# Maxima in bf16, and products with V gathered into fewer stretches

**Profile.** How to read it: one execution, slowest core, us unless ns; L and a number is a source line. 1 busy time by engine, 2 the same in 40 slices (tenths; PEclk the granted TensorE clock), 3 DMA queues, 4 the chain that set the end, 5 groups by cost and what they waited for, 6 DMA issues and landing times.

```text
span 109.9 us, 2057 instructions; the slowest of 8 cores (109.0 to 109.9 us)
## 1 busy us (share of the span) xinstructions
PE 97.8 (89%) x730; PEld 54.7 (50%) x730; DVE 71.8 (65%) x229; ACT 58.5 (53%) x112; POOL 33.5 (30%) x87
## 2 busy tenths in 40 slices
PE   5999898879995999799999999999898889999910
PEld 2358453529884573334546435533263436647900
DVE  0463389398898819999869947900058880799480
ACT  2221633393884459900049745938693575558181
POOL 3079121810001280000005503605455218592000
PEclk9999999999999999999999999999999999999998
DMA  1999999999400006826720612500000000000003
GB/s 41 200 283 322 283 328 349 352 343 340 178 0 6 0 3 213 172 85 169 141 42 10 173 33 66 160 0 2 0 0 6 0 0 0 0 0 0 6 0 95
DMA packets 4801, 12.09 MB, mean 110 GB/s; under 512 B 781, under 2 KB 3063, under 8 KB 4535
## 3 DMA queue, kind: packets, MB, share of 16 engines
q1 hardware_dynamic: 4485, 11.82, 37.2%
q10 hardware_dynamic: 306, 0.14, 0.5%
HBM read 10.61 MB, written 1.31 MB: 108 GB/s over the span
## 4 chain that ended last, share of the span: by engine, by line
PE 65%; DVE 16%; ACT 12%; issue 3%; POOL 1%; ACTq 0%; DVEq 0%
PE banks L610 61%; DVE mx L1255 4%; ACT probs L556 4%; PE banks L725 2%; DVE x L1077 2%; DVE st L1036 2%; DVE prod L1085 2%; PE banks L635 1%; ACT wdnT L491 1%; DVE xn L1114 1%; DVE mv L1042 1%; ACT logs L447 1%; ACT x L604 1%; ACT probs L494 1%; DVE part L1100 1%
## 5 line engine op out<-in xcount | busy, mean ns | idle before, releaser
L1255 DVE TENSOR_REDUCE mx<-banks 128x1 f32<-128x512 f32 (+3 forms) x44 | 25.2, 635 | 4.0 <-PE banks L610 3.5
L556 ACT ACTIVATE probs<-banks 128x1024 f32<-128x1024 f32 x20 | 19.8, 1022 | 13.9 <-PE banks L610 13.5
L610 PE MATMUL banks<-idle 128*128 128x512 bf16 x80 | 24.0, 414 | 1.5 <-DVE idle L1141 1.2
L399 POOL TENSOR_SCALAR_AFFINE_SELECT probs<-probs 128x256 f32<-128x256 f32 (+1 forms) x21 | 8.8, 441 | 28.7 <-ACT probs L556 28.3
L610 PE MATMUL banks<-k_in_group,q_in_place 128*128 128x512 bf16 (+3 forms) x64 | 16.4, 303 | 0.8 <-DVE mx L1255 0.4
L610 PE MATMUL banks<-Q,K 73*128 73x384 bf16 (+2 forms) x64 | 13.6, 301 | 0.2 <-issue 0.2
L610 PEld LDWEIGHTS banks<-idle 128*128 128x128 bf16 x80 | 7.8, 103 | 9.6 <-issue 1.6
L610 PE MATMUL banks<-probs,V 128*32 128x256 f32 (+3 forms) x144 | 11.1, 410 | 0.6 <-POOL probs L399 0.5
L610 PE MATMUL banks<-causal,ident 128*128 128x128 bf16 (+1 forms) x52 | 11.6, 231 | 0.0
L610 PEld LDWEIGHTS banks<-k_in_group,q_in_place 128*128 128x128 bf16 x64 | 5.6, 97 | 7.8 <-DVE mx L1255 5.2
L610 PE MATMUL banks<-xT,p 128*128 128x256 f32 (+2 forms) x24 | 9.3, 509 | 0.1
(11 more groups left out here) (150 smaller groups left out, 154.0 us busy)
## 6 DMA issues: line engine op xcount, KB each, us to landing
TW1T<-in_TW1T SPq DMA_DIRECT2D x1, 2048.0 KB, 19.7
TW2T<-in_TW2T SPq DMA_DIRECT2D x1, 2048.0 KB, 23.9
p<-in_p SPq DMA_DIRECT2D x2, 704.0 KB, 10.0
Q<-q_parts SPq DMA_DIRECT2D x12, 96.0 KB
K<-k_parts SPq DMA_DIRECT2D x12, 96.0 KB
p<-in_p SPq DMA_DIRECT2D x1, 828.0 KB, 12.4
k_parts<-qkp SPq DMA_DIRECT2D x2, 256.0 KB, 3.6
p<-in_p SPq DMA_DIRECT2D x1, 448.0 KB, 6.6
```

Of the source, the lines that this page charges most:

```text
L399: last = nc.gpsimd.affine_select(out=diagonals, in_=diagonals, pattern=[[0, diagonals.shape[1]], [1, P]], base=0, channel_multiplier=-1, c ...
L556: nc.scalar.activation(probs[:, g % 2, 2 * j:2 * j + 2, :], ps[:, bank:bank + 2, :], ACT.Exp, scale=SCALE)\
L610: return nc.tensor.matmul(o, lhsT, rhs, start=start, stop=stop, **kw)
L1255: nc.vector.tensor_reduce(out=mx[:, first:first + heads, t], in_=scores, op=ALU.max, axis=AX_X)\
```

**Starting point.**

| | us |
|---|---|
| timed runs | 111.75, 120.9, 121.32 |
| the profiled execution's own time | 111.71 |
| its span, slowest core | 109.9 |
| TensorE busy | 97.8 (89%) |
| VectorE busy | 71.8 (65%) |
| ScalarE busy | 58.5 (53%) |
| GpSimd busy | 33.5 (30%) |
| granted clock of TensorE, mean | 0.991 to 0.998 on the eight cores |

**Task.**

```
q, k, v = x @ Wq + bq, x @ Wk + bk, x @ Wv + bv
scores  = (q . k + mask) / sqrt(8)          # mask: -inf for later keys
attn    = softmax(scores)                    # 16 heads, 512 queries, 512 keys
out     = attn . v
x       = x + layernorm(out)
```

**Patch.** The tile of maxima becomes bf16 and its transposition a bf16 matmul with the bf16 identity. The products with V of the first two groups, of which key tiles 0 and 1 stood behind the score with lag 11 and tiles 3 and 2 behind lag 13, all stand behind lag 13 (scores 13 and 23). Those of the third group stood behind scores 29, 31, 32 and 33; they stand behind 31 (tiles 0, 1) and 33 (tiles 3, 2).

```diff
-WEIGH_AFTER = ((11, 0), (11, 1), (13, 3), (13, 2))
-LATE_WEIGH_AFTER = ((9, 0), (11, 1), (12, 3), (13, 2))
+WEIGH_AFTER = ((13, 0), (13, 1), (13, 3), (13, 2))
+LATE_WEIGH_AFTER = ((11, 0), (11, 1), (13, 3), (13, 2))
...
-        mx = sb("mx", [P, H, T])
+        mx = sb("mx", [P, H, T], BF16)
...
-                mm(ps[0:HG * T, 7, 0:P], mx[:, g * HG:(g + 1) * HG].rearrange("p h t -> p (h t)"), ident[:]).then_inc(a_st, 1)
+                mm(ps[0:HG * T, 7, 0:P], mx[:, g * HG:(g + 1) * HG].rearrange("p h t -> p (h t)"), ident16[:]).then_inc(a_st, 1)
```

**Forecast.** The limit was taken to pass between engines: TensorE busy, VectorE's last maxima, then ScalarE's exponentials setting the pace. 0.5 us from earlier work plus 0.3 from the order made 0.8 off 111.7: 110.9 us, range 110.1 to 111.8.

**After the run.** Run time went down by 0.72%.

The kernel after is faster by 0.7%: the ratio to the kernel before is 0.9928, 95% interval [0.9913, 0.9943], that is 0.8 us of 111.7, or about 110.9 us. The profiled execution took 111.1 us against 111.71. One die of the chip is slowed in some executions of either kernel (up to 121 us); such runs are left out of every ratio here.

A forecast was written before the change was run, and what follows sets the result against it.

The forecast's parts named there:

- less TensorE work ahead of the last maxima: Before 66.78 us, one bf16 transposition and one joined stretch bring VectorE's last run of maxima forward by some 0.5 us.
- the new order: Behind the last maxima, reordered scores and products with V let ScalarE's exponentials start earlier: 0.3 us on the path.
- About 0.3 us goes, four times.: Each of four transpositions of maxima holds TensorE 0.33 us in f32, an estimated 0.05 to 0.1 in bf16.
- Joining the stretches takes away four switches,: On TensorE, joined products with V remove four switches between bf16 and f32, estimated at 0.1 to 0.25 us each.
- ScalarE closes most of its 1.75 us of idleness.: Scores 22 and 23 no longer wait behind the second group's products, so most of ScalarE's 1.75 us wait goes.
- The third group's order: Scores 30, 31 precede the first key tile, 32, 33 run together; last four exponentials start near 78.4 to 78.8, not 79.39.
- nothing lost behind it: The 0.8 us gained on the path was to arrive whole, with no loss behind it.
- The way to the other side,: Uninterrupted products of over 2 us starve VectorE and ScalarE by one more exponential; tail 0.8 us later, at 112.5 us.

**Why the prediction came out, and which of its steps did not.**

In this part times called marks are counted from the first matmul of the second set of scores (scores 0 to 39, ten a group of heads), in the trace of each kernel's slowest core. A pair is one exponential of ScalarE over two scores; pair 19 is the last. A join is the gathering of a group's products with V into one stretch.

The prediction was 110.9 us, 0.8 us under the kernel before, from two terms: 0.5 us from less TensorE work ahead of the last maxima, and 0.3 us from the new order. Measured were 0.8 us by time (ratio 0.9928 [0.9913, 0.9943]) and 0.56 us by the marks. The first term measured 0.33 us, the second 0.24, and two terms of 0.17 and -0.18 us that the sum did not have cancelled each other. The total held and its makeup did not, so that it held is in part luck.

**The main cause.** The gain is that of two of the three edits: the bf16 maxima with their transposition, alone 0.47 us (ratio 0.9958, interval [0.9941, 0.9975]), and the third group's products behind scores 31 and 33, alone 0.31 us (0.9972, [0.9957, 0.9988]). The joined stretches of the first two groups, alone, gave no gain (1.0016, [0.9997, 1.0035]). With the first two edits and no joins the kernel ended its last exponential 27.67 us behind the first score, exactly where the whole change ends it (28.23 before), at a ratio of 0.9931 [0.9904, 0.9958]. By the marks the whole sum is 0.33 (two transpositions ahead of the last maxima) + 0.17 (the last transposition) - 0.18 (the second join) + 0.24 (the third group) = 0.56 us.

**"About 0.3 us goes, four times."** Mis-sized, and counted wrong. A transposition costs TensorE 0.17 us less, 0.33 to 0.16 between its start and the next. The prediction had put the bf16 one at 0.05 to 0.1 us. It had also taken the 0.31 us from the scores before it (0.22 is usual) as part of the switch to f32; in bf16 it is 0.31 as before, so it is not. The Trainium skill, "FP8 and Floating Point Precision", section TensorE Precision Notes, has true FP32 as 4 passes through the array; by that, with bf16 matmuls of 128 columns starting 0.05 us apart here, the estimate is 0.2 us for f32 and 0.15 us less in bf16. The trace agrees with the difference (0.17), while either transposition held TensorE for some 0.1 us more than the estimate. Of the four, the first lies in the lead-in, paced by VectorE, as the prediction had it. But the second, which the prediction left out, falls just when VectorE has emptied its banks at the start of the mixed stretch: its gap of 0.17 us in a run of twelve maxima (7.21 us before, 7.04 with bf16 maxima alone) went too. For the stretch ahead of the last maxima one transposition at 0.3 us was forecast, and two at 0.17 came: the two errors nearly cancelled. The fourth, behind the last maxima, brings another 0.17 us and stood in no term of the sum.

**"Joining the stretches takes away four switches," each 0.1 to 0.25 us.** The size is right and the step failed, because none of it was on the path. With the joins alone, TensorE's work fell by 0.23 us where the first group's two stretches became one (1.74 + 0.89 to 2.40 us), but ahead of them TensorE now waited for a free bank of maxima: one matmul started 0.45 us behind its predecessor instead of 0.22. VectorE's idle time became 0.23 + 2.20 us in place of 1.45 + 0.23 + 0.69, and its last eight maxima began no earlier (11.65 us behind the first score in both). The second group's join even costs: its products used to run while VectorE still reduced the last maxima; joined, they all stand behind the last transposition, and TensorE sits idle for 0.35 us waiting for the last maximum. Undoing that join alone brought score 24 0.18 us forward (18.58 to 18.40 us behind the first score).

**"ScalarE closes most of its 1.75 us of idleness."** Wrong: the idle time moved from in front of pair 11 to in front of pair 12, where it is 2.10 us. Pair 11 came earlier, but the scores that pair 12 needs come only behind 2.3 us of products.

**What kept the second join from hurting.** It makes the last row of maxima (which becomes a row of Q and so is needed by the last group's scores) earlier, since ScalarE copies it at 71.92 us and not behind pair 11, at 73.73 us with the second group split again. That row goes to Q by a DMA that takes 1.7 us from issue to landing. With the second group split again, the last group's first scores waited 0.79 us, for that landing, and all of the 0.18 us was lost. With no joins at all they waited 0.78 us for it; with the row made earlier besides, they waited 0.33 us, for ScalarE, and pair 19 ended 0.15 us earlier. So the join pays 0.18 us and gets 0.18 us back.

**The third group's order: 0.3 us forecast, 0.24 by the marks and 0.31 by time.** The size is right, and the mechanism in the main. Before, score 32 stood behind a product that waited 0.46 us for its mask at 77.50 us. With the third group's products moved alone, both key tiles run in 1.71 us without that wait; in the whole change they take 1.99 us, since the second again waits for its mask. Pair 16 begins at 78.52 us, inside the forecast 78.4 to 78.8. But "nothing lost behind it" missed: 0.30 us of idleness opens ahead of pair 17, and of the 0.78 us gained at pair 16 only 0.56 is left at the end of pair 19.

**The way to the other side,** starved engines and a later tail, happened in small. VectorE and ScalarE wait longer in one piece (2.19 and 2.10 us), but ScalarE's two waits of 1.75 and 0.34 us before were as long in sum, and the price of the joins alone was 0.17 us and not 0.8.

**What is open.** The marks give 0.56 us and the time 0.64 to 0.97 us; the single edits add up by time to 0.47 - 0.18 + 0.31 = 0.60 us. The remainder is 0.1 to 0.4 us. A part may lie ahead of the marks. Before, the first score began 0.31 us late on the slowest core and 0.24 us late on another. On the slowest core the first group's row of maxima was issued at 49.38 us and took 5.7 us to land in Q, which is 55.1 us, and the first score began at 55.13. With bf16 maxima the row is issued 0.16 us earlier. Of the 24 cores traced with f32 maxima (three kernels) four began late by 0.1 us or more, of the 40 with bf16 maxima (five kernels) none. So the first transposition may not be worth nothing after all on every core; no run separates this from chance, and each kernel has one traced execution.

**What to carry to other kernels.**

Work saved on the busiest engine counts only where that engine is the one being waited for: look in the trace for the consumer's gaps around each saved piece, not at the engine's busy share. When work is gathered into one stretch, ask which wait stands in front of the stretch, and what used to run under that wait. And a small copy that feeds a DMA needs its place in the program by the landing time, not by its length: here 0.25 us of ScalarE at the wrong side of one exponential cost 0.15 us, about as much as a whole transposition gained.

**What the runs showed of the hardware.**

The transposition of maxima started 0.31 us behind a 512-column matmul, in f32 and in bf16 alike, where the next bf16 matmul of a stream starts after 0.22; the profile shows no idleness there. It stands behind a semaphore wait, and that the wait is the reason is my reading; no run took it away.

Bf16 matmuls of 512 columns start 0.22 us apart throughout the changed stretch, at a granted clock of 1.00, the upper of the two levels. The Trainium skill, "TensorE: Matmul & The Clock Gate", section Back-to-back issue gap, gives both about 131 ns sustained and 216 ns isolated for this size; the trace agrees with the second alone.

The same 4 KB row of maxima, copied by DMA into Q, landed 1.6 to 1.7 us after its issue for the last three groups on the slowest core of the kernel before, and 5.7 us after it for the first group. For the first group it took 3.3 to 5.7 us over the 64 cores traced, at most 4.9 us where the maxima were bf16. What makes the first one slow was not tried.
